# An expert stage's output product: from full-precision fp32 to three fp32r passes over split operands

## The diff under test

The output product becomes three fp32r passes: high Wo x high avT, low Wo x high avT, high Wo x low avT. ScalarE casts Wo of expert t to its high part in step t, GpSimd subtracts to make the low part behind the low part of Wqkv, ScalarE's copy of `avT` now writes fp32r, and VectorE makes the low part of `avT` from PSUM between the cosine products and the row maxima of the step. The raw Wo has two buffers in place of four, its parts four each.

```diff
--- before.py
+++ after.py
@@ -963,9 +963,13 @@
         self.high_made = ctx.enter_context(nc.semaphore("e_high"))
         self.low_made = ctx.enter_context(nc.semaphore("e_low"))
         self.qkv = [sb(f"w_e{j}", DC * 3 * HP) for j in range(2)]
-        self.out = [sb(f"wo_e{j}", D) for j in range(4)]
+        self.out = [sb(f"wo_e{j}", D) for j in range(2)]
+        self.out_high = [sb(f"wo_e_hi{j}", D, F32R) for j in range(4)]
+        self.out_low = [sb(f"wo_e_lo{j}", D, F32R) for j in range(4)]
+        self.out_made = ctx.enter_context(nc.semaphore("e_out_high"))
+        self.out_low_made = ctx.enter_context(nc.semaphore("e_out_low"))
         self.qkv_in = [ctx.enter_context(nc.semaphore(f"e_qkv{j}")) for j in range(2)]
-        self.out_in = [ctx.enter_context(nc.semaphore(f"e_out{j}")) for j in range(4)]
+        self.out_in = [ctx.enter_context(nc.semaphore(f"e_out{j}")) for j in range(2)]
 
 
 def expert_weights_high(nc, act, weights, e):
@@ -979,13 +983,24 @@
                             ALU.subtract).then_inc(weights.low_made, 1)
 
 
+def expert_out_high(nc, act, weights, e):
+    act.wait_ge(weights.out_in[e % 2], 16 * (e // 2 + 1))
+    nc.scalar.copy(weights.out_high[e % 4][:], weights.out[e % 2][:]).then_inc(weights.out_made, 1)
+
+
+def expert_out_low(nc, pool, weights, e):
+    pool.wait_ge(weights.out_made, e + 1)
+    nc.gpsimd.tensor_tensor(weights.out_low[e % 4][:], weights.out[e % 2][:],
+                            weights.out_high[e % 4][:].bitcast(F32), ALU.subtract).then_inc(weights.out_low_made, 1)
+
+
 def load_expert_qkv(sp, io, weights, e):
     sp.dma_start(weights.qkv[e % 2][:].rearrange("p (c n) -> p c n", c=DC),
                  io["L0_ffn_Wqkv"][e].rearrange("(c p) n -> p c n", p=P)).then_inc(weights.qkv_in[e % 2], 16)
 
 
 def load_expert_out(sp, io, weights, e):
-    sp.dma_start(weights.out[e % 4][:], io["L0_ffn_Wo"][e]).then_inc(weights.out_in[e % 4], 16)
+    sp.dma_start(weights.out[e % 2][:], io["L0_ffn_Wo"][e]).then_inc(weights.out_in[e % 2], 16)
 
 
 def build_experts(nc, io, consts, weights, slot_parts, slot_angles, slot_out):
@@ -997,7 +1012,6 @@
         def sem(name):
             return ctx.enter_context(nc.semaphore(name))
 
-        wo_e = weights.out
         turned = sb("turned", 2 * NS)
         straight = sb("straight", 2 * NS, 2 * ROT)
         qk = [sb(f"qk{j}", 2 * NS) for j in range(2)]
@@ -1005,7 +1019,9 @@
         s_e = sb("s_e", NG * GS, GS)
         a_e = sb("a_e", NG * GS, GS)
         aT = sb("aT", NG * GS, GS)
-        avT = sb("avT", NS)
+        avT = ctx.enter_context(nc.sbuf_tensor("avT_hi", [P, NS], F32R))
+        avT_low = ctx.enter_context(nc.sbuf_tensor("avT_lo", [P, NS], F32R))
+        d_av = sem("d_av")
         vT = sb("vT", NS)
         mask_k = ctx.enter_context(nc.sbuf_tensor("mask_k", [GS, GS], BF16))
         mask_i = ctx.enter_context(nc.sbuf_tensor("mask_i", [GS, NG * GS], BF16))
@@ -1033,7 +1049,7 @@
             for e in range(2, E):
                 wait(sp, weights.low_made, e - 1)
                 load_expert_qkv(sp, io, weights, e)
-                wait(sp, m_o, e - 3)
+                wait(sp, weights.out_low_made, e - 1)
                 load_expert_out(sp, io, weights, e)
 
         @block.tensor
@@ -1096,7 +1112,7 @@
             def attend(u):
                 wait(pe, a_aT, u + 1)
                 wait(pe, a_v, u + 1)
-                wait(pe, a_av, u)
+                wait(pe, d_av, u)
                 for g in range(NG):
                     last = nc.tensor.matmul(p_av[:, g * GS:(g + 1) * GS], v[u % 4][:, g * HP:(g + 1) * HP],
                                             aT[:, g * GS:(g + 1) * GS], start=True, stop=True)
@@ -1104,11 +1120,15 @@
 
             def project(u):
                 wait(pe, a_av, u + 1)
-                wait(pe, weights.out_in[u % 4], 16 * (u // 4 + 1))
+                wait(pe, weights.out_low_made, u + 1)
                 wait(pe, a_o, DC * u)
-                for c in range(DC):
-                    last = nc.tensor.matmul(p_o[:, c * 512:c * 512 + NS], wo_e[u % 4][:, c * P:(c + 1) * P],
-                                            avT[:], start=True, stop=True)
+                for n, (w, x) in enumerate(three_passes((weights.out_high[u % 4], weights.out_low[u % 4]),
+                                                        (avT, avT_low))):
+                    if n == 2:
+                        wait(pe, d_av, u + 1)
+                    for c in range(DC):
+                        last = nc.tensor.matmul(p_o[:, c * 512:c * 512 + NS], w[:, c * P:(c + 1) * P],
+                                                x[:], start=n == 0, stop=n == 2)
                 last.then_inc(m_o, 1)
 
             def step(t, j):
@@ -1142,6 +1162,9 @@
                 if exists(t + 1, E):
                     wait(act, m_v, t)
                     expert_weights_high(nc, act, weights, t + 1)
+                if exists(t, E):
+                    wait(act, m_o, t - 3)
+                    expert_out_high(nc, act, weights, t)
                 if exists(t - 2, E):
                     wait(act, m_aT, t - 1)
                     nc.scalar.copy(aT[:], p_aT[0:GS, 0:NG * GS]).then_inc(a_aT, 1)
@@ -1152,6 +1175,7 @@
                                    view(p_qk, 2 * ROT, P - 2 * ROT, 0, [[512, 2], [1, NS]])).then_inc(a_rest, 1)
                 if exists(t - 2, E):
                     wait(act, m_av, t - 1)
+                    wait(act, m_o, t - 2)
                     nc.scalar.copy(avT[:], p_av[:, 0:NS]).then_inc(a_av, 1)
                 if exists(t, E):
                     wait(act, m_vT, t + 1)
@@ -1190,6 +1214,11 @@
                                                 ALU.mult).then_inc(d_turn, 1)
                 if exists(t, E):
                     times_cosines(t)
+                if exists(t - 2, E):
+                    wait(dve, a_av, t - 1)
+                    wait(dve, m_o, t - 2)
+                    nc.vector.tensor_tensor(avT_low[:], p_av[:, 0:NS], avT[:].bitcast(F32), ALU.subtract
+                                            ).then_inc(d_av, 1)
                 if exists(t - 1, E):
                     u = t - 1
                     wait(dve, m_s, u + 1)
@@ -1220,6 +1249,7 @@
                 if exists(t + 1, E):
                     wait(pool, m_v, t)
                     expert_weights_low(nc, pool, weights, t + 1)
+                expert_out_low(nc, pool, weights, t)
                 wait(pool, d_turn, 2 * (t + 1))
                 wait(pool, d_rope, 2 * (t + 1))
                 wait(pool, m_s, t - 1)
```

## What the kernel has to compute

```python
logits = sigmoid(einsum('bth,eh->bte', X, Wr))
topk_vals, topk_I = top_k(logits.transpose(0, 2, 1), k)        # k = 6 of 49 tokens, per image and expert
Xg = take_along_axis(X, idx_flat[:, :, None], axis=1)
Q, K, V = split(einsum('beki,eij->bekj', Xg, Wqkv), 3, axis=-1)
# rotary turn of the first 64 columns of Q and K by the token's position
scores = where(M, einsum('bekd,bemd->bekm', Q, K) / sqrt(HP), -inf)
AV = einsum('bekm,bemd->bekd', softmax(scores), V) * topk_vals[..., None]
Xpre = einsum('bekj,eji->beki', AV, Wo)                         # the product that is changed
out = zeros.at[batch, idx_flat].add(Xpre)
```

## The kernel as it stood

| what | value |
|---|---|
| time, median of 3 runs (lowest to highest) | 452.83 us (451.35 to 452.91) |
| profiled execution: its time, its span | 451.82 us, 450.0 us |
| granted TensorE clock in the expert stage | 1.00 of full speed |
| 6 us of a steady expert step, 377 to 383 us: busy PE, DVE, ACT, POOL | 6.00, 4.18, 4.09, 2.63 us |
| last 9 us of the expert stage, 413 to 422 us: busy PE, DVE, ACT, POOL | 6.66, 1.28, 2.78, 0.00 us |
| DVE's waits for the query-key product ahead of the rotary turn (L1187) | 11.1 us in 7 waits |
| output product (L1110), in all | 32 records, 11.8 us busy |

### Its profile

The page is one execution under the profiler, slowest core; times in us unless marked ns, Lnnn a source line. Parts: engine busy times, 40 slices in busy tenths (PEclk is TensorE's granted clock), DMA queues, the critical chain, the costliest instruction groups (busy, mean ns, idle before and its releaser), DMA issues. The chain is left out here.

```text
span 450.0 us, 12242 instructions
## 1 busy us (share of the span) xinstructions
PE 400.3 (89%) x4646; PEld 350.6 (78%) x4646; DVE 300.8 (67%) x676; ACT 217.9 (48%) x567; POOL 266.5 (59%) x247
## 2 busy tenths in 40 slices
PE   3896689999999999999999978887499889998796
PEld 3896678898889889888888867666398778997684
DVE  2775467686687688578677768586386576765154
ACT  3433444545546536626735635644103347664463
POOL 8675348869879888978978855534214264541000
PEclk9998699999999999999999999999799999999999
DMA  8431011111211211111110000000200212200044
GB/s 237 181 87 49 2 28 45 39 30 28 56 30 28 56 28 31 33 51 28 30 28 1 4 1 2 4 1 2 76 20 0 77 53 68 76 12 1 0 144 143
DMA packets 10951, 20.41 MB, mean 45 GB/s; under 512 B 1152, under 2 KB 5632, under 8 KB 10896
## 3 DMA queue, kind: packets, MB, share of 16 engines
q1 hardware_dynamic: 10896, 19.64, 14.7%
HBM read 16.43 MB, written 3.21 MB: 44 GB/s over the span
## 5 line engine op out<-in xcount | busy, mean ns | idle before, releaser
L523 ACT COPY probsT<-p_pT 128x392 f32<-128x392 f32 x64 | 28.0, 489 | 70.3 <-PE p_pT L279 70.3
L701 POOL TENSOR_TENSOR patch_lo<-patches,patch_hi 128x588 fp32r<-128x588 f32 x22 | 32.3, 1467 | 27.2 <-ACT patch_hi L459 27.2
L646 DVE TENSOR_REDUCE row_max<-p_s 128x16 f32<-128x784 f32 x32 | 31.2, 974 | 25.2 <-PE p_s L261 25.2
L738 POOL TENSOR_SCALAR xn<-h_all,moments,rstd 98x256 f32<-98x256 f32 x32 | 39.8, 1243 | 3.3
L771 POOL TENSOR_SCALAR xn_all<-h_all,moments,rstd 98x256 f32<-98x256 f32 x32 | 39.4, 1231 | 3.3
L338 PE MATMUL p_s<-w_tok_hi,patch_hi 128*98 128x256 f32 x192 | 31.4, 301 | 7.1 <-ACT w_tok_hi L489 7.1
L475 ACT COPY v_blocks<-p_s 49x128 f32<-49x128 f32 x128 | 33.4, 261 | 8.4 <-PE p_s L316 5.6
L530 ACT ACTIVATE probs<-scores 128x392 f32<-128x392 f32 x64 | 30.9, 532 | 10.6 <-DVE scores L651 10.6
L768 POOL TENSOR_TENSOR rstd<-var_eps,minus_half 98x1 f32<-98x1 f32 x32 | 18.2, 570 | 28.4 <-DVE var_eps L677 28.4
L279 PE MATMUL p_pT<-consts,probs 128*128 128x128 f32 x256 | 35.0, 280 | 0.0
L279 PEld LDWEIGHTS p_pT<-consts,probs 128*128 128x128 f32 x256 | 27.4, 141 | 9.3 <-issue 9.2
(11 more groups left out here) (164 smaller groups left out, 1091.8 us busy)
## 6 DMA issues: line engine op xcount, KB each, us to landing
patches<-in_patchesT SPq DMA_DIRECT2D x27, 294.0 KB, 2.7
out_rows<-final SPq DMA_DIRECT2D x8, 392.0 KB
w_e<-in_L_ffn_Wqkv SPq DMA_DIRECT2D x8, 384.0 KB, 3.2
k_blocks<-in_patchesT SPq DMA_DIRECT2D x5, 294.0 KB, 7.7
wo_e<-in_L_ffn_Wo SPq DMA_DIRECT2D x8, 128.0 KB, 2.5
k_blocks<-in_L_tok_W SPq DMA_DIRECT2D x2, 384.0 KB, 4.8
k_blocks<-in_L_attn_w_qkv SPq DMA_DIRECT2D x1, 768.0 KB, 9.2
consts<-in_consts SPq DMA_DIRECT2D x1, 344.0 KB, 8.8
```

Of the source, the lines that this page charges most:

```text
L646: nc.vector.tensor_reduce(row_max[:], view(p_s, 0, P, 0, [[512, STRIPS], [T, SH], [1, T]]), AX, ALU.max).then_inc(dve_max, 1)
L701: nc.gpsimd.tensor_tensor(patch_parts[u % 2][1][:], raw_patches(u), patch_parts[u % 2][0][:].bitcast(F32), ALU.subtract).then_inc(pool_plo, 1)
L738: nc.gpsimd.tensor_scalar(xn[u % 2][0:TOK, :], h_all[0:TOK, u * D:(u + 1) * D], moments[0:TOK, 0:1], rstd[0:TOK, 0:1], ALU.subtract, ALU.m ...
```

## On the chip

The kernel needs nearly the same time, 0.46% more.

The changed kernel took 453.79 us (median of 22 runs, 451.09 to 457.41) against 451.56 us for the kernel before, run beside it (22 runs, 449.75 to 454.15). The ratio is 1.0046, 95% interval [1.0026, 1.0066]: slower by about 2 us. The profiled execution took 453.76 us with a span of 452.0 us and a mean granted TensorE clock of 0.969 (before: 451.82 us, 450.0 us, 0.977).

What follows compares the result with a forecast made beforehand. The prediction took TensorE to set the pace in the expert steps. Minus 0.8 (steady steps), plus 0.55 and 0.6 (drain), minus 0.3 us (last product) came to about zero: 452.7 us, range 451.2 to 454.3 us.

Steps and rivals of the forecast that it cites:

- Two fp32 products held TensorE for 1.28 us, six fp32r passes would hold it 1.15 us: Output product in steady expert steps: each gives back about 0.13 us, perhaps 0.2 us; five steps, 0.65 to 1.0 us.
- The casts and subtractions of the weights are hidden, and VectorE's subtraction fits in the steady steps: Steady steps: ScalarE and GpSimd use idle time; VectorE's estimated 0.55 us fits in its wait of about 1.1 us.
- In the drain VectorE's subtraction delays the maxima and with them the transposes: Drain: step 6's normalised weights 0.55 us later; next maxima 2 us later, transposes near 416.5 us, costing 0.6 us.
- The sum is about zero: Whole kernel: minus 0.8, plus 0.55, plus 0.6, minus 0.3 us, about zero; chance 0.82 within half a per cent.
- a wait of TensorE was priced at its length alone: Drain: TensorE's 1.36 us wait for step 6's normalised weights ends 0.55 us later, entered as plus 0.55 us.
- 1.3 us behind the padding products as free slack: Drain, step after step 6's weights: 1.3 us of the transposes' delay was slack, leaving a cost of 0.6 us.
- The strongest way to slower was that VectorE would bind the steady steps: VectorE closes its loop with TensorE: six steps each 0.4 us longer, with drain about 456 us; 0.11 for slower overall.

## Afterwards

### Why the prediction was wrong

The main cause: TensorE's granted clock falls to half in the last two steps of the expert stage, in which the pipeline only drains, and the work at half clock costs more than the cheaper product gives back. It is the change's longer waits of TensorE there that bring this about; this is shown for the waits taken together, not for each of them. In the profile of the changed kernel the clock was 0.50 from about 417.5 to 424 us (1.00 throughout the same stretch before), and from the first expert product to the first scatter product it was 70.46 us instead of 68.52 us. With TensorE's waits in those steps filled by padding products the same change took 450.50 us, 0.9987 [0.9968, 1.0006] of the kernel before, while without the padding it took 452.35 us on the same chip, 1.0045 [1.0027, 1.0062]. The kernel before with the same padding was at 1.0009 [0.9989, 1.0030], so padding as such gains nothing. Even with the waits filled the change is not faster than the kernel before beyond the noise.

The forecast was a change of about nothing, 452.7 us against the 452.83 us then on record for the kernel before; measured were 453.79 us against 451.56 us, about 2 us more. That 453.79 us lies between the 451.2 and 454.3 us of the forecast is luck: the kernel before measured lower when it was run beside the change, and the forecast holds nothing that would have made it slower by 2 us.

Point by point:

- *Two fp32 products held TensorE for 1.28 us, six fp32r passes would hold it 1.15 us.* Right in kind, too careful in size: 1.04 us, the first pair of passes taking 0.51 us of records like the others and not 0.59 us as in the values product (that no first weight load is exposed there, as the prediction allowed for, fits, but was not shown). A step went from 6.99 to about 6.75 us; five such steps give 1.2 us, where 0.8 us went into the sum.
- *The casts and subtractions of the weights are hidden, and VectorE's subtraction fits in the steady steps.* Right: VectorE still waits about 0.4 us per step for the query-key product, where it had waited 1.1 us, and in 6 us of a steady step (377 to 383 us) ScalarE is busy for 4.40 us instead of 4.09 us, GpSimd for 3.36 us instead of 2.63 us, while the step got shorter.
- *In the drain VectorE's subtraction delays the maxima and with them the transposes.* Right: the transposes of expert 7 lost 0.40 us on those of expert 6 (6.42 against 6.02 us between them; 0.6 us was forecast). The delay of the transposes of expert 6 was 0.47 us, not 0.55 us (their wait is 1.57 us with the subtraction alone and 1.10 us before): VectorE's next operation starts 0.47 us after the subtraction (404.92 and 405.39 us), whose record lasts 0.54 us. The wait itself grew by 0.72 us, to 1.82 us; the other 0.25 us is the shorter product, with which TensorE arrives sooner.
- *The sum is about zero.* Without the clock it was a little better than that: with the waits filled and the clock up in both kernels, the stretch from the first expert product to the first scatter product is 0.54 us shorter with the change (67.99 against 68.53 us, one profile of each).
- *The step that failed: a wait of TensorE was priced at its length alone.* The prediction saw the wait ahead of the transposes of expert 6 grow, priced it at plus 0.55 us, and took 1.3 us behind the padding products as free slack. The sum had no term for the clock and gave no reason for leaving it out. TensorE's wait grew from 1.10 to 1.82 us and another of 0.45 us appeared ahead of those of expert 7; the granted clock fell in each of the three profiled executions of the change, twice at about 417 us and once at about 409 us, and stayed at 1.00 in that stretch of the one profiled execution of the kernel before. The missing term is the last output product, 2.33 instead of 1.59 us, and the scatter's first products, 3.59 instead of 2.09 us: plus 2.24 us, against 0.29 us by which the last output product had started sooner.
- *The strongest way to slower was that VectorE would bind the steady steps.* It did not: VectorE's wait for TensorE remained in every one.

VectorE's operation alone is enough to bring the clock down: the kernel before with that subtraction alone, its product still in fp32, took 454.13 us against 451.16 us, 1.0054 [1.0030, 1.0078], with the clock at 0.50 from the last product into the scatter. What the three passes do without it was not tried. Nor is it the added chain of work in the first draining step as such: with the subtraction moved out of that chain in the drain, the kernel still took 1.0054 [1.0032, 1.0076]; in its profile the wait ahead of the transposes of expert 6 was 1.84 us, and the clock fell right behind it.

The Trainium skill, "TensorE: Matmul & The Clock Gate", section "What's actually happening", says that TensorE's clock is gated down when the engine has been idle and given back by activity; "A second HAM failure mode: psum-queue depth-cycling" adds that frequent small idle times between groups of products can do it too. The traces agree with the second: no wait of the drain was longer than 1.84 us, and between the waits TensorE worked. The first section also says that the looked-at stretch runs freely and doesn't start with the kernel; that the fall comes at 409 us in one execution and at 417 us in another of the same code fits this, though no run here shows the mechanism.

What stays open is which waits do it. In the profiles the fall goes with the long wait: the clock fell in all five executions in which TensorE's wait ahead of the transposes of expert 6 was 1.57 to 1.84 us, and in none of the six in which it was 1.10 us or less. But with this longest wait alone filled, down to 0.49 us, the change still took 1.0047 [1.0018, 1.0076], with a mean clock of 0.970 against 0.975 of the kernel before, although its waits ahead of the last output product, 2.67 us in all, were shorter together than the 2.80 us of the kernel before. Its profiled execution was one of the fast ones, with the clock up; no slow one was profiled. So the length of the waits does not by itself say whether the clock falls, and the waits of half a microsecond were not tried one by one.

### What to carry to other kernels

An operation that hides behind a busy engine in the steady steps of a pipeline comes into the open in its drain, and if TensorE waits for it there, price the wait twice: once by its length, once by what the next products cost at half clock. Padding products next to TensorE's waits in a kernel can mark a place where the clock is at stake: do not count their room as free slack. If such an operation must be added, try filling all waits of the drain, not the longest alone, and look at the granted clock of the stretch behind it before believing a sum of durations.

### What the runs showed of the hardware that was not expected

Waits far shorter than the stretch at half clock went ahead of it. In the five profiled executions in which TensorE waited 1.57 to 1.84 us ahead of the transposes of expert 6, with waits of about half a microsecond behind, the granted clock went to 0.50, right behind the wait or only some 9 us later: about 408 us after a wait that ended at 407.29 us, about 409 us after one that ended at 408.27 us, 417.5 us after one that ended at 408.50 us. Where the longest wait there was 1.10 us or less the clock stayed at 1.00 in the six executions profiled; this is no rule, for the change with that wait alone filled was as slow as without the padding (1.0047 of the kernel before), at a mean clock of 0.970 against 0.975. The clock stayed down for about 7 us in four of the five executions and about 10 us in one, although TensorE was busy in most of that time. At half clock a pair of fp32r passes of 384 columns took 0.84 us instead of 0.51 us, and 0.64 us instead of 0.35 us from start to start.
